# Sending two more tiles through the transposed dense layer, with the last norm cut by tile and additions moved to GpSimd

## What was changed

Tiles 0 and 1 of the second half now also take the way of the first half: transposed dense layer, tanh with its bias, addition of `x1T`, transpose back, copy. Tiles 2 and 3 keep the natural way. The last norm (second norm of the second half) is cut into three steps, tile 0, tile 1 and tiles 2 with 3, in place of two halves, and its images are shared out anew among the engines. The mix of the second half's third tile is copied from PSUM by ScalarE, and GpSimd adds `base` to it. Four of the six tanh additions go to GpSimd. The first output copy of ScalarE moves behind the root, its second one is replaced by copies at the end, and VectorE copies output tiles 1, 2 and 3 of the first half. The order of the stores follows. The very last tile's output (tile 1 of the second half) is copied and stored in two pieces.

```diff
-O_ACT = range(0, 2)
+BACK = [(0, 0), (0, 1), (0, 2), (0, 3), (1, 0), (1, 1)]
+NATURAL = [(1, 2), (1, 3)]
+SUM_POOL = [(0, 0), (0, 1), (0, 2), (1, 0)]
+SUM_DVE = [(0, 3), (1, 1)]
+O_ACT = [(0, 0), (1, 0), (1, 1)]
+O_DVE = [(0, 1), (0, 2), (0, 3), (1, 1)]
+K_POOL = 2
+LAST_SHARES = [(range(0, 5), (), range(5, BH)), (range(0, 4), range(4, 6), range(6, BH)), (range(0, 4), range(4, 6), range(6, BH))]
 SHARES = [[(range(0, 4), range(4, 6), range(6, BH)), (range(0, 5), range(5, BH), ())],
...
-OWN_BANK = {("y", 1, 0): 0, ("y", 1, 1): 1}
+OWN_BANK = {("y", 1, 1): 0, ("y", 1, 2): 1}
 JOBS = [(stage, half, k) for stage, half in RING_ORDER for k in range(K)]
...
-LAST = [("y", 0, 0), ("y", 0, 1), ("y", 0, 2), ("y", 0, 3), ("x1", 1, 0), ("x1", 1, 1), ("x1", 1, 2), ("o", 0, 0),
-        ("o", 0, 1), ("x1", 1, 3), ("o", 0, 2), ("o", 0, 3), ("y", 1, 2), ("y", 1, 3)]
-LAST_BANK = [0, 1, 2, 3, 4, 5, 2, 0, 1, 3, 0, 1, 0, 1]
+LAST = [("y", 0, 0), ("y", 0, 1), ("y", 0, 2), ("y", 0, 3), ("x1", 1, 2), ("x1", 1, 3), ("o", 0, 0), ("o", 0, 1), ("o", 0, 2),
+        ("y", 1, 0), ("o", 0, 3), ("y", 1, 3), ("o", 1, 0), ("o", 1, 1),
+        ("o_rest", 1, 1)]
+LAST_BANK = [0, 1, 2, 3, 4, 5, 0, 1, 2, 3, 0, 1, 3, 2, 0]
 for job, n in zip(LAST, LAST_BANK):
...
         mask_done = sem("mask_done")
-        sum_done, o_dve_read = sem("sum_done"), sem("o_dve_read")
+        sum_dve, sum_pool, o_dve_read = sem("sum_dve"), sem("sum_pool"), sem("o_dve_read")
+        mix_copied, pool_added = sem("mix_copied"), sem("pool_added")
         s_psum, max_done, exp_done = sem("s_psum"), sem("max_done"), sem("exp_done")
...
         def of_part(t, b, part):
...
+        def of_step(t, b, i):
+            first, last = ((0, TW), (TW, WP), (WP, W))[i]
+            return of_image(t, b)[:, first:last, :]
...
         def bank_read(stage, h, k):
             if stage == "o":
-                return (read["o"], k + 1) if k in O_ACT else (o_dve_read, k + 1 - len(O_ACT))
-            return read[stage], (k + 1 if stage == "x1" else tile_no(h, k))
+                return (read["o"], O_ACT.index((h, k)) + 1) if (h, k) in O_ACT else (o_dve_read, O_DVE.index((h, k)) + 1)
+            if stage == "x1":
+                return read["x1"], NATURAL.index((h, k)) + 1
+            if stage == "mix" and h == 1:
+                return (mix_copied, 1) if k == K_POOL else (read["mix"], K + k + 1 - (k > K_POOL))
+            return read[stage], tile_no(h, k)
         def pieces(h, k):
...
+        HALF_TILE = (slice(0, TN // 2), slice(TN // 2, TN))
...
             for k in range(K):
...
             stores = 0
-            for h, k in ((0, 0), (0, 1), (0, 2), (1, 0), (0, 3), (1, 1), (1, 2), (1, 3)):
+            for h, k in BACK[:4] + NATURAL:
                 for i, piece in enumerate(pieces(h, k)):
-                    sem_read, count = bank_read("o" if h == 0 else "x1", h, k)
+                    sem_read, count = bank_read("x1" if (h, k) in NATURAL else "o", h, k)
                     sp.wait_ge(sem_read, count + i)
...
                     stores += 1
+            sp.wait_ge(*bank_read("o", 1, 0))
+            sp.dma_start(tile(out_n[1], 0), tile(y_nat[1], 0)).then_inc(out_done, 16)
+            for sem_read, count, piece in ((read["o"], len(O_ACT), HALF_TILE[0]), (o_dve_read, len(O_DVE), HALF_TILE[1])):
+                sp.wait_ge(sem_read, count)
+                sp.dma_start(tile(out_n[1], 1)[:, piece], tile(y_nat[1], 1)[:, piece]).then_inc(out_done, 16)
+            stores += 3
             sp.wait_ge(out_done, 16 * stores)
         @block.gpsimd
...
+            def last_normalise(src, to):
+                pool.wait_ge(shift_done[1][1], 1)
+                for i, shares in enumerate(LAST_SHARES):
+                    for b in shares[2]:
+                        last = pool.tensor_scalar(of_step(to[1], b, i), of_step(src[1], b, i), factor(1, 1)[:, b:b + 1],
+                                                  shift[1][1][:, b:b + 1], ALU.mult, ALU.add)
+                    last.then_inc(norm_pool[1][1], 1)
+            def add_tanh(h, k):
+                pool.wait_ge(read["y"], tile_no(h, k))
+                pool.tensor_tensor(tile(th[h], k), tile(x1T[h], k), tile(th[h], k), ALU.add).then_inc(sum_pool, 1)
...
             inverse_root(0)
-            for h in range(HALVES):
-                normalise(1, x1T, x1hat, h)
+            normalise(1, x1T, x1hat, 0)
+            pool.wait_ge(mix_copied, 1)
+            pool.tensor_tensor(tile(x1T[1], K_POOL), tile(x1T[1], K_POOL), tile(base[1], K_POOL), ALU.add).then_inc(pool_added, 1)
+            for h, k in SUM_POOL[:3]:
+                add_tanh(h, k)
+            last_normalise(x1T, x1hat)
+            add_tanh(*SUM_POOL[3])
...
         def _(act):
...
                     elif stage == "y":
-                        bias_of = vec[:, B1:B1 + 1] if h == 0 else 0.0
+                        bias_of = vec[:, B1:B1 + 1] if (h, k) in BACK else 0.0
                         for piece in pieces(h, k)[:-1]:
...
+            def last_normalise(src, to):
+                act.wait_ge(shift_done[1][1], 1)
+                for i, shares in enumerate(LAST_SHARES):
+                    if shares[1]:
+                        for b in shares[1]:
+                            last = act.activation(of_step(to[1], b, i), of_step(src[1], b, i), ACT.Identity,
+                                                  bias=shift[1][1][:, b:b + 1], scale=factor(1, 1)[:, b:b + 1])
+                        last.then_inc(norm_act[1][1], 1)
+            def output_copy(h, k, piece=slice(0, TN)):
+                act.wait_ge(made["o"], BACK.index((h, k)) + 1)
+                act.copy(tile(y_nat[h], k)[:, piece], bank("o", h, k)[:, piece]).then_inc(read["o"], 1)
...
             normalise(1, x1T, x1hat, 0)
+            act.wait_ge(made["mix"], tile_no(1, K_POOL))
+            act.copy(tile(x1T[1], K_POOL), bank("mix", 1, K_POOL)[:, :]).then_inc(mix_copied, 1)
             evacuate("y", th, 0)
             act.preload_act_table(ACT.Sqrt)
-            evacuate("o", y_nat, 0, O_ACT[:1])
             roots(1, 1)
+            output_copy(0, 0)
             act.preload_act_table(ACT.Tanh)
-            normalise(1, x1T, x1hat, 1)
-            evacuate("o", y_nat, 0, O_ACT[1:])
+            last_normalise(x1T, x1hat)
             evacuate("y", th, 1)
+            output_copy(1, 0)
+            output_copy(1, 1, HALF_TILE[0])
...
         def _(pe):
...
+            def wait_last_normalised(k):
+                i = min(k, KP)
+                pe.wait_ge(norm_dve[1][1], i + 1)
+                if i:
+                    pe.wait_ge(norm_act[1][1], i)
+                pe.wait_ge(norm_pool[1][1], i + 1)
...
             def x1_natural(h, k):
-                pe.wait_ge(read["mix"], tile_no(h, k))
+                if k == K_POOL:
+                    pe.wait_ge(pool_added, 1)
+                else:
+                    pe.wait_ge(*bank_read("mix", h, k))
                 transposes("x1", x1T, h, k)
             def dense_transposed(h, k):
                 o = take_bank("y", h, k)
-                wait_normalised(1, h, k)
+                if h == 0:
+                    wait_normalised(1, h, k)
+                else:
+                    wait_last_normalised(k)
                 pe.matmul(o[:, :], w_sb[:, W1], tile(x1hat[h], k), start=True, stop=True).then_inc(made["y"], 1)
             def output_natural(h, k):
-                pe.wait_ge(sum_done, k + 1)
-                transposes("o", th, h, k)
+                if (h, k) in SUM_POOL:
+                    pe.wait_ge(sum_pool, SUM_POOL.index((h, k)) + 1)
+                else:
+                    pe.wait_ge(sum_dve, SUM_DVE.index((h, k)) + 1)
+                if (h, k) != BACK[-1]:
+                    transposes("o", th, h, k)
+                    return
+                for stage, columns in (("o", range(0, TW // 2)), ("o_rest", range(TW // 2, TW))):
+                    out_t = take_bank(stage, h, k)
+                    for i in columns:
+                        last = pe.transpose(col(out_t, i), col(th[h], TW * k + i), ident[:, :])
+                    last.then_inc(made["o"], 1)
...
             def dense(h, k):
                 o = bank("y", h, k)
-                wait_normalised(1, h, k)
+                wait_last_normalised(k)
                 for i in range(TW):
...
             for k in range(K):
                 dense_transposed(0, k)
-            x1_natural(1, 0)
-            x1_natural(1, 1)
+            x1_natural(1, 2)
             group_means(1, 1)
-            x1_natural(1, 2)
+            x1_natural(1, 3)
+            group_variance(1, 1)
             output_natural(0, 0)
-            group_variance(1, 1)
             output_natural(0, 1)
-            x1_natural(1, 3)
-            dense_bias(1, 0)
             output_natural(0, 2)
             pe.wait_ge(var_done[1][1], 1)
-            dense_bias(1, 1)
-            dense(1, 0)
-            dense(1, 1)
+            dense_bias(1, 2)
             output_natural(0, 3)
```

(40 more changed lines are left out.)

## The program it belongs to

```python
def reference(x, gamma, beta, wq, bq, wk, bk, wv, bv, wo, bo, W, b):
    # x: (16, 16, 16, 128) float32, random normal; group norm (32 groups of 4 channels)
    def _gn(v, G=32, eps=1e-05):
        g = v.reshape(B_, H_, W_, G, C_ // G)
        m = jnp.mean(g, axis=(1, 2, 4), keepdims=True)
        s = jnp.var(g, axis=(1, 2, 4), keepdims=True)
        return ((g - m) / jnp.sqrt(s + eps)).reshape(v.shape)
    def _L0_conv_ref(x, ...):
        mean = jnp.mean(x, axis=(1, 2), keepdims=True)
        var = jnp.var(x, axis=(1, 2), keepdims=True)
        xn = (x - mean) * jax.lax.rsqrt(var + EPS) * gamma + beta
        q, k, v = xn @ wq + bq, xn @ wk + bk, xn @ wv + bv      # over c
        qf, kf, vf = (t.reshape(B, H, W * C) for t in (q, k, v))
        attn = jax.nn.softmax(jnp.einsum('bid,bjd->bij', qf, kf) * 128 ** -0.5, axis=2)
        out = jnp.einsum('bij,bjd->bid', attn, vf).reshape(B, H, W, C)
        return x + jnp.einsum('bhwc,cd->bhwd', out, wo) + bo
    x = x + _L0_conv_ref(_gn(x), ...)
    x = x + jnp.tanh(jnp.einsum('bhwc,cd->bhwd', _gn(x), W) + b)
    return x
```

## The kernel as it stood

| what | value |
|---|---|
| median time of 3 runs | 66.48 us (66.46 to 66.65) |
| the profiled execution's own time | 66.75 us |
| its span in the profile | 65.0 us |
| granted TensorE clock, mean | 0.997 of full speed |
| busy: TensorE matmul, VectorE, ScalarE, GpSimd | 57.2, 47.9, 36.9, 31.5 us |
| time on the chain that ended last: TensorE, VectorE, ScalarE, DMA | 50%, 27%, 10%, 5% |
| HBM read, written | 2.43 MB, 2.10 MB |

### Its profile

How to read it: one execution, slowest core, us unless ns; L and a number is a source line. 1 busy time by engine, 2 the same in 40 slices (tenths; PEclk the granted TensorE clock), 3 DMA queues, 4 the chain that set the end, 5 groups by cost and what they waited for, 6 DMA issues and landing times.

```text
span 65.0 us, 1202 instructions
## 1 busy us (share of the span) xinstructions
PE 57.2 (88%) x375; PEld 44.7 (69%) x376; DVE 47.9 (74%) x200; ACT 36.9 (57%) x77; POOL 31.5 (48%) x57
## 2 busy tenths in 40 slices
PE   1999958699999999999999999999999999799600
PEld 0339646495548799899845999999943785687500
DVE  0038999689799679977999434645999999987440
ACT  0703737419988089976057300979548879982500
POOL 5870030109899899202998999794000006800000
PEclk9999999999999999999999999999999999999998
DMA  0589991000000000000000000000000004039962
GB/s 0 140 299 296 303 381 76 0 0 5 0 10 0 0 0 0 0 0 5 0 0 10 5 0 0 0 0 0 0 0 0 5 0 161 5 150 329 328 244 84
DMA packets 2749, 4.61 MB, mean 71 GB/s; under 512 B 435, under 2 KB 694, under 8 KB 2742
## 3 DMA queue, kind: packets, MB, share of 16 engines
q1 hardware_dynamic: 2592, 4.52, 20.4%
q10 hardware_dynamic: 150, 0.01, 0.1%
HBM read 2.43 MB, written 2.10 MB: 70 GB/s over the span
## 4 chain that ended last, share of the span: by engine, by line
PE 50%; DVE 27%; ACT 10%; DMA 5%; issue 2%; ACTq 1%; DVEq 1%
DVE stats L609 12%; PE ring L490 11%; PE own L479 9%; PE ring L503 8%; PE ring L472 5%; DMA b<-bias_dram 5%; PE ring L527 3%; DVE mv L615 3%; PE own L527 3%; DVE x1T L683 3%; ACT xhat L361 2%; PE ring L420 2%; ACT L403 2%; ACT xT L331 1%; PE own L454 1%
## 5 line engine op out<-in xcount | busy, mean ns | idle before, releaser
L298 POOL TENSOR_SCALAR x1hat<-x1T,rstd,shift 128x128 f32<-128x128 f32 x10 | 5.1, 527 | 9.9 <-DVE shift L646 9.9
L286 POOL TENSOR_SCALAR base<-xT,base_affine 128x256 f32<-128x256 f32 x16 | 8.6, 562 | 0.2
L479 PEld LDWEIGHTS own<-xhat,qT 128*128 128x128 f32 x64 | 7.8, 192 | 1.0 <-issue 1.0
L479 PE MATMUL own<-xhat,qT 128*128 128x128 f32 x64 | 8.4, 280 | 0.0
L490 PE MATMUL ring<-AM,xhat 128*128 128x128 f32 x64 | 7.9, 278 | 0.0
L503 PE MATMUL ring<-probsT,v_nat 128*128 128x128 f32 x64 | 7.6, 277 | 0.0
L490 PEld LDWEIGHTS ring<-AM,xhat 128*128 128x128 f32 x64 | 7.5, 193 | 0.0
L323 ACT ACTIVATE qT<-ring,u_kq 128x512 f32<-128x512 f32 x8 | 5.4, 692 | 3.5 <-PE ring L472 3.5
L472 PE MATMUL ring<-xhat,AM 128*128 128x512 f32 x16 | 7.3, 597 | 0.1
L503 PEld LDWEIGHTS ring<-probsT,v_nat 128*128 128x128 f32 x64 | 7.3, 192 | 0.0
L534 PE MATMUL ring<-idle 128*128 128x512 bf16 x16 | 6.1, 510 | 1.4 <-POOL idle L241 1.4
(11 more groups left out here) (113 smaller groups left out, 100.9 us busy)
## 6 DMA issues: line engine op xcount, KB each, us to landing
x_nat<-x_dram SPq DMA_DIRECT2D x8, 256.0 KB, 5.6
out_dram<-y_nat SPq DMA_DIRECT2D x7, 256.0 KB, 2.8
w_sb<-weights_dram SPq DMA_DIRECT2D x1, 320.0 KB, 5.6
out_dram<-y_nat SPq DMA_DIRECT2D x2, 128.0 KB, 2.1
vec<-vectors_dram ACTq DMA_DIRECT2D x1, 3.5 KB, 3.8
b<-bias_dram ACTq DMA_DIRECT2D x1, 1.5 KB
```

The source lines that it names most:

```text
L286: last = pool.tensor_scalar(of_image(base[h], b), of_image(xT[h], b), base_affine[h][:, 0, b:b + 1], base_affine[h][:, 1, b:b + 1], ALU.mu ...
L479: pe.matmul(o, col(qT[h], w), col(xhat[h], w), start=(w == 0), stop=(w == W - 1))
```

## A guess before measuring

Bound by the second half's statistics, norm and dense chain, and beside it the output stores. Of 1.1 us gained in compute the stores leave about 0.05; it gave 0.18, so 66.3 us, range 65.6 to 66.9.

## Timing with the edit

The kernel now needs 2.8% more time.

The change made the kernel slower: 68.48 us (median of 4 runs, 68.14 to 71.12) against 66.56 us, a ratio of 1.0276 with a 95% interval of 1.0222 to 1.0331. The profiled execution took 68.49 us, with a span of 66.8 us (before 65.0) and a mean granted TensorE clock of 0.983 (before 0.997). Up to 64 us the granted clock was 1.00; it fell only behind that, where TensorE has nothing left to do, so the clock is not what the end of the kernel lost. The ratio leaves out one disturbed run of each kernel, 71.12 and 67.67 us. The two chips of the later runs gave the unchanged kernel medians of 67.44 and 67.59 us, so each of those runs is read as a ratio to the kernel before on its own chip.

What follows compares the result with a forecast made beforehand.

Steps and rivals of the forecast that it cites:

- VectorE's statistics start 0.65 us earlier: Second half: the third mix addition (0.69 us) leaves VectorE, GpSimd adds the tile in about 1.2, so statistics begin 0.65 earlier.
- The norm starts 0.65 us earlier: Last norm: with the square-root table in at 52.6 and a 0.68 us tanh addition, it starts at 53.5, not 54.2.
- The norm's small pieces cost more: Last norm: smaller pieces cost more instructions; GpSimd needs about 3.4 us for seven, to 56.9, VectorE 3.0, to 56.5.
- The last result is in SBUF 1.1 us earlier: End of compute: last dense tile ends near 59.5 (before 61.2), last piece is in SBUF at 61.3, 1.1 us earlier.
- Four tiles from 60.0 us on take 3.0 us at 350 GB/s, so the data ends where it ended before: Final stores: 1.05 MB from 60.0, plus 0.85 to first byte and 3.0, end at 63.85, against 63.9 before.
- The strongest other way: GpSimd's additions and norm pieces and VectorE slow each other by 0.5 us; bunched end shifts to 66.9 us; slower: chance 0.3.

## Review

### Why the prediction was wrong

The main cause: the change made the output leave later and closer together. Its engines needed 0.72 us less for the last stretch (17.17 in place of 17.89 us, from VectorE's first mix addition of the second half to the last result in SBUF), but from the last result to the end of the span it took 4.78 us in place of 2.55.

Two runs show it from both sides. The kernel before, with nothing changed but that two ready tiles (0 and 1 of the second half) were stored last, needed the same 17.89 us for that stretch and still became slower by the factor 1.0285 (1.0203 to 1.0366). The change itself has 1.0276 (1.0222 to 1.0331). The changed kernel, with five of its tiles stored ahead of the rest (they sent other data, the same bytes), was level with the kernel before, 1.0004 (0.995 to 1.0057).

Point by point:

- **VectorE's statistics start 0.65 us earlier: right.** They started at 48.80 us in place of 49.11, in a run whose last stretch began 0.29 later, so they came 0.60 earlier. GpSimd's addition of a tile took 1.27 us (forecast 1.2).
- **The norm starts 0.65 us earlier: wrong.** It started at 54.42 in place of 54.15, which is 0.02 earlier once the 0.29 of later start are taken off. The prediction let GpSimd add tanh tiles beside VectorE's small steps at no price. VectorE's square of 8 columns with both inputs in SBUF began at 51.96 and took 0.87 us. It ended at 52.83, just behind the GpSimd addition that ended at 52.80. In the kernel before, with GpSimd idle, the same square took 0.17. With one input in PSUM, GpSimd adding as before, it took 0.17 us, and the chain from there to the factors was 0.62 us shorter. VectorE's subtraction and copy that read PSUM at 51.68 and 51.76, beside the same additions, took 0.16 and 0.17 us. The Trainium skill, in "SBUF — State Buffer", "Who interferes with whom", says that a VectorE instruction with two SBUF inputs contends with a GpSimd instruction that reads SBUF; by that rule, the trace agrees, 0.87 us against 0.17.
- **The norm's small pieces cost more: right in size.** GpSimd took 3.25 us for its seven (forecast 3.4), VectorE 3.16 for its share (3.0).
- **The last result is in SBUF 1.1 us earlier: mis-sized.** The last stretch was 0.72 us shorter. Nothing of that came ahead of the norm, where the square took the gain; from the norm's start on it was 7.60 us in place of 8.30, a gain of 0.70 where the prediction had about 0.5.
- **Four tiles from 60.0 us on take 3.0 us at 350 GB/s, so the data ends where it ended before: this is the step that failed.** It was the right place to look, since the prediction said that the stores would not move along, but the term was too small, and nothing in the sum stood for the row of issues. The data ended at 65.8, where the forecast was 63.85. The first late store was issued at 58.21 (forecast 57.2), after the lost norm start. The fourth store's issue took 1.18 us where 0.33 is usual, and the DMA engines moved next to nothing from 60.4 to 61.0; so its 0.26 MB fell behind that pause, and 1.33 MB had to go after 61.0, not 1.05. And a rate read off spaced stores was given to bunched ones: behind the pause it was 277 GB/s, with about 1.2 us near 200 to 240. At 277 GB/s, 0.28 MB are 1.0 us, and 1.05 MB take 3.8 us in place of 3.0. Those 1.8 us and the 0.15 by which the data started later than 60.85 give 65.8. In the kernel before with its two ready tiles stored last, where no issue was held up, 1.05 MB took 3.6 us, at 291 GB/s; so the bunch is slow without the long issue too.
- **The strongest other way had the right side, but hardly the right reason.** This rival was that GpSimd and VectorE slow each other by 0.5 us, to 66.9 us. The 0.62 us on the chain were there, but they only ate part of the compute gain: the last stretch was still 0.72 us shorter, and the time was 68.48, above the end of the range (66.9).

What the kernel before had going for it was the order: it sent two second-half tiles in the gaps between later results, and at its last result it had 0.35 MB still to move (the slices from 62.5 us on). The changed kernel had 1.0 MB (those from 61.9 on).

Two things stay open. One is why the rate falls in the bunch. The rows of 1 KB are not needed for it: with the two tiles that are stored in pieces stored whole, in rows of 2 KB, the rate still dipped to 172 GB/s. In the changed kernel the DMA engines were busy all the time in the dip (share 1.10 at 242 GB/s, from 62 to 63 us, against 1.00 at 361 from 59 to 60), so there each packet took longer. In the kernel before with two ready tiles stored last they were not (0.74 at 262 GB/s, from 62 to 63), so there the row of issues may have set the rate.

The other is how the added 2.2 us split between the row of issues on SyncE and the moving data. In the changed kernel the last issue came 1.23 us after its data and landed 3.11 us later; before it was 0.07 and 2.12. With three first-half tiles sent early (with other data) it was 1.22 and 2.63, at a ratio of 1.0165 (1.0003 to 1.0326). With the last three stores issued by ScalarE it was 0.51 and 3.78, at 1.0196 (1.0105 to 1.0287). With the two tiles stored whole, two issues fewer, it was 0.62 and 3.11, at 1.0278 (1.0172 to 1.0383). Backlog and issues are close to each other, taking away one leaves the other, and these intervals overlap.

### What to carry to other kernels

At the end of a kernel, list the moments at which each piece of output is ready, and lay the store of each behind the one before, with the issue time (0.33 us alone, 0.45 in a row here) and the rate seen for stores in such a row. Work that the engines save can be worth nothing if the tiles come ready together. Don't hold a ready tile back to the end of the store order: in this kernel holding back two cost 2.85%. Before giving GpSimd an addition in SBUF, look at what small two-input steps VectorE has on the chain at that moment, and try to feed one of their inputs from PSUM (0.62 us on the chain here; its worth in time was not settled).

### What the runs showed of the hardware

- A VectorE instruction of 8 columns with both inputs in SBUF waited out a GpSimd addition of 512 columns: 0.87 us, against 0.17 with GpSimd idle and 0.17 with one input in PSUM. In the four variants of the changed kernel that left the square as it was it took 0.85 to 0.87 us, and in all five it ended 0.02 to 0.03 us behind the GpSimd addition.
- Stores issued in a row from one queue began 0.47 to 0.51 us apart, the second of a row 0.38 behind the first; an issue took 0.43 to 0.46 us in a row and 0.33 with room around it. For stores of 128 KB such a row feeds about 270 GB/s (0.13 MB every 0.49 us), an estimate from these rows.
- Stores that moved 350 GB/s when spaced fell for about 1 us to between 172 and 240 GB/s once 1 MB and more was sent in one bunch, in the changed kernel, with whole tiles, and in the kernel before with its order changed. In the changed kernel a packet of 2 KB took 156 ns on average between 62.2 and 63.4 us, against 89 between 58.9 and 60.4.
- In the changed kernel a packet of 16 KB on an instruction queue ran from 59.25 to 60.42 us, and the store issue begun at 59.41 ended only at 60.59. The same pairing stood in five of its variants: the packet ended at 59.98, 60.77, 60.00, 56.99 and 58.47, the long issue at 60.14, 61.07, 60.38, 57.26 and 58.84. In the kernel before the packet ran from 54.58 to 56.22, with no store to issue, and none took over 0.43. With its order changed it ran from 57.75 to 58.87, and a store issue begun at 58.73 took 0.36. That the packet holds the issue up is what the times suggest; no run took the packet away. The Trainium skill, in "Runtime: NRT & Kernel Launch", "Instruction fetch mechanics", says that instructions are fetched in blocks of 16 KiB by DMA and that the cost is mostly hidden; the size agrees with the packet. That its cost is hidden agrees with the kernel before, and not with the changed kernel, where the issue beside it took 1.18 us in place of 0.33, if the packet is what held it up.
